# Attention of chosen tokens: value products of four heads in turn, negated scores, x1 in place

**Profile.** One profiled execution on the slowest core, in us unless ns is written; L12 is line 12 of the kernel. 1 busy time (PEld: TensorE's weight loads), 2 busy tenths in 40 slices (PEclk: granted clock), 3 DMA queues, 4 the chain that ended last, 5 costly groups with the idle time before them and its releaser, 6 DMA issues. The chain is left out here.

```text
span 2152.2 us, 72985 instructions
## 1 busy us (share of the span) xinstructions
PE 1952.0 (91%) x32700; PEld 1653.4 (77%) x32700; DVE 1426.0 (66%) x3475; ACT 882.0 (41%) x1504; POOL 152.4 (7%) x187
## 2 busy tenths in 40 slices
PE   4999999999999999999999996179899999987998
PEld 4888888888888888888888885158677777766897
DVE  5676776777766676676676663776577777776222
ACT  3343443443343343443343341225566666654110
POOL 1000000000000000000000001041000000000100
PEclk9999999999999999999999997589899999998999
DMA  3111111111111111111111101146200000004100
GB/s 123 33 32 52 43 32 52 42 33 52 42 32 52 42 32 52 42 32 57 38 32 56 39 22 41 59 125 192 75 11 11 11 17 15 2 1 157 49 11 20
DMA packets 61061, 100.37 MB, mean 47 GB/s; under 512 B 4608, under 2 KB 25104, under 8 KB 60752
## 3 DMA queue, kind: packets, MB, share of 16 engines
q1 hardware_dynamic: 54976, 76.56, 11.7%
q0 software_dynamic: 5776, 19.15, 2.9%
HBM read 51.13 MB, written 27.26 MB: 36 GB/s over the span
## 5 line engine op out<-in xcount | busy, mean ns | idle before, releaser
L330 POOL TENSOR_TENSOR As<-T 128x512 f32<-128x512 f32 x64 | 82.6, 1290 | 1235.8 <-DVE T L599 1235.8
L1869 DVE CUSTOM_DVE_ANT_0 Sm<-Sp,mc 128x1023 f32<-128x1023 f32 x128 | 155.7, 1216 | 15.0 <-PE Sp L1911 7.6
L1773 ACT ACTIVATE Sm<-Sm,mxs 128x1023 f32<-128x1023 f32 x128 | 147.1, 1149 | 36.8 <-DVE mxs L1871 36.7
L384 ACT ACTIVATE Pq<-Pq 128x1024 f32<-128x1024 f32 x64 | 67.9, 1061 | 147.8 <-DVE Pq L574 147.8
L1939 PE MATMUL Op<-PTs,V 128*32 128x128 f32 (+1 forms) x2048 | 126.0, 276 | 0.9 <-DVE PTs L1820 0.9
L1911 PE MATMUL Sp<-KS,QS 128*128 128x512 f32 x256 | 94.8, 453 | 31.4 <-DVE mxs L1871 31.4
L1939 PEld LDWEIGHTS Op<-PTs,V 128*32 128x32 f32 (+1 forms) x2048 | 108.3, 111 | 12.0 <-issue 10.6
L1820 DVE COPY PTs<-Tp 128x512 f32<-128x512 f32 x128 | 88.5, 692 | 41.3 <-PE Tp L1923 41.2
L364 ACT ACTIVATE QT<-proj 128x512 f32<-128x512 f32 x64 | 38.0, 594 | 188.6 <-PE proj L747 188.6
L571 DVE TENSOR_REDUCE mx<-S 128x16 f32<-128x1024 f32 x64 | 78.0, 1219 | 51.8 <-PE S L804 51.7
L348 ACT ACTIVATE DV<-proj 128x512 f32<-128x512 f32 x64 | 38.2, 597 | 177.7 <-PE proj L757 177.7
(11 more groups left out here) (314 smaller groups left out, 4913.0 us busy)
## 6 DMA issues: line engine op xcount, KB each, us to landing
VS<-DV SPq DMA_DIRECT2D x64, 264.0 KB, 4.0
xin<-in_x SPq DMA_DIRECT2D x32, 512.0 KB, 5.8
out_rows<-outt SPq DMA_DIRECT2D x64, 256.0 KB, 2.0
mask_columns<-x1T SPq DMA_DIRECT2D x16, 512.0 KB, 5.5
xs<-in_w SPq DMA_DIRECT2D x16, 512.0 KB, 4.7
QT<-in_wqT SPq DMA_DIRECT2D x1, 1024.0 KB, 10.5
KT<-in_wkT SPq DMA_DIRECT2D x1, 1024.0 KB, 12.7
SQT<-in_wvT SPq DMA_DIRECT2D x1, 1024.0 KB, 14.9
```

Of the source, the lines that this page charges most:

```text
L330: pool.tensor_tensor(As[:, :], T1[:, :], T2[:, :], ALU.add).then_inc(s_as, 1)
L1773: act.activation(Sm[:, h % 4, 0:KC], Sm[:, h % 4, 0:KC], ACT.Exp, bias=mxs[:, h % 4, 1:2], accum_out=rsum[:, b, h:h + 1]).then_inc(s_e, 1)
L1869: link(dve.tensor_tensor_reduce(Sm[:, h % 4, 0:KC], Sp[h % 2][:, 0:KC], mc[:, b, 0:KC], 1.0, -3.0e38, ALU.add, ALU.max, mxs[:, h % 4, 0:1]))
```

**Starting point.**

| | before |
|---|---|
| time, median of 3 | 2153.17 us (2151.97 to 2156.85) |
| profiled execution | 2154.18 us, span 2152.2 us |
| mean granted TensorE clock | 0.967 |
| TensorE busy (matmul) | 1952.0 us, 91% |
| VectorE busy | 1426.0 us, 66% |
| ScalarE busy | 882.0 us, 41% |

**Task.**

```python
def reference(x, ...):                       # x: 8192 rows of 512
    xn = layernorm(x)
    return x + infini_attention(xn, ...) + feed_forward(xn, ...)

def feed_forward(x, ...):                    # 16 heads of 32
    weights = (x @ router_w)[..., 0] + router_b[0]
    k = int(0.125 * s)                       # 1024, kc = 1023
    topv, topi = jax.lax.top_k(weights, k)
    sel_mask = (weights > topv[:, -1][:, None]).astype(x.dtype)
    sel_idx = jnp.sort(topi[:, :kc], axis=1)
    ...
    hn = rmsnorm(x_sel, ln1)
    q = rope(heads(hn @ wq), pos_sel)
    kk = rope(heads(hn @ wk), pos_sel)
    v = heads(hn @ wv)
    sc = jnp.einsum('bhqd,bhkd->bhqk', q, kk) / np.sqrt(hd)
    sc = sc + m_sel[:, None]                 # causal mask of the chosen rows
    a = jax.nn.softmax(sc, axis=-1)
    o = jnp.einsum('bhqk,bhkd->bhqd', a, v).transpose(0, 2, 1, 3).reshape(b, kc, d) @ wo
    x1 = x_sel + o
    x2 = x1 + gelu(rmsnorm(x1, ln2) @ w1) @ w2
    proc = x2 * w_sel[..., None]
    out = zeros_like(x).at[bidx, sel_idx].set(proc)
    return out + x * (1.0 - sel_mask)[..., None]
```

**Modification.** The value products of four heads (`values(t, g, part)`) go through the four quarters of the output partitions in turn, for four key blocks in each of two consecutive steps, and stand ahead of the turn in their step; before, two heads went in turn for all eight key blocks in one step, behind the turn. `PTs` has five places and not four, and a place is free when the four heads of its former owner's group are done. The keys' mask and the query's scale are negated ahead of the stage, so scores come out negated: VectorE takes their minimum, and the exponential takes scale -1 and the minimum itself as bias; the instruction that negated the maximum is gone. x1 is written straight to its place in `xs2` and read from there, without a copy; `h2` shares its memory with `On`.

```diff
--- before.py
+++ after.py
@@ -1412,7 +1412,8 @@
                         act.wait_ge(s_mt, n + 1)
                         if u >= 2 and e == 0:
                             act.wait_ge(s_mw[hh], 16 * (u // 2))
-                        act.activation(mcol[:, hh, e * 512:e * 512 + 512], tb[n % 2][:, :], ACT.Copy).then_inc(s_mc, 1)
+                        act.activation(mcol[:, hh, e * 512:e * 512 + 512], tb[n % 2][:, :], ACT.Copy,
+                                       scale=-1.0).then_inc(s_mc, 1)
 
                 def high_h(t):
                     act.wait_ge(s_ht, t + 1)
@@ -1491,7 +1492,7 @@
                 def turns(n):
                     q = EARLY[n]
                     dve.wait_ge(s_sin, n + 1)
-                    for u, scale in ((0, float(INV)), (1, 1.0)):
+                    for u, scale in ((0, -float(INV)), (1, 1.0)):
                         mark(dve.tensor_scalar(coss[:, u, q, :], cos[:, q, :], scale, None, ALU.mult))
                         mark(dve.tensor_scalar(sins[:, u, q, :], sin[:, q, :], scale, None, ALU.mult))
                         mark(dve.tensor_scalar(nsins[:, u, q, :], sin[:, q, :], -scale, None, ALU.mult))
@@ -1662,15 +1663,15 @@
             qst = sb("qst", [P, H, 4, DK], F32R, c=c2_)
             mc = sb("mc", [P, 2, K], c=c2_)
             Sm = sb("Sm", [P, 4, K], c=c2_)
-            mxs = sb("mxs", [P, 4, 2], c=c2_)
+            least = sb("least", [P, 4], c=c2_)
             rsum = sb("rsum", [P, 2, H], c=c2_)
             rinv = sb("rinv", [P, H], c=c2_)
-            PTs = sb("PTs", [P, 4, Q, P], c=c2_)
+            SLOTS = 5
+            PTs = sb("PTs", [P, SLOTS, Q, P], c=c2_)
             OTs = sb("OTs", [P, G, P], c=c2_)
             On = sb("On", [P, D], c=c2_)
             OnT = sb("OnT", [P, G, P], c=c2_)
-            x1c = sb("x1c", [P, D], c=c2_)
-            h2 = sb("h2", [P, D], c=c2_)
+            h2 = On
             m1 = sb("m1", [P, 1], c=c2_)
             v1 = sb("v1", [P, 1], c=c2_)
             r1 = sb("r1", [P, 1], c=c2_)
@@ -1706,7 +1707,15 @@
             s_x1 = sem("s_x1", c2_)
             s_dv = sem("s_dv", c2_)
             KC = K - 1
-            HP = H // 2
+
+            def slot(t, h):
+                return (t * H + h) % SLOTS
+
+            def read_before(eng, t, h):
+
+                n = t * H + h - SLOTS
+                if n >= 0:
+                    eng.wait_ge(s_pv, n // 4 + 1)
 
             def tile(t):
 
@@ -1741,13 +1750,12 @@
             def _(act):
                 def take_t(t, h):
                     act.wait_ge(s_t, t * (2 * H) + (2 * h + 1))
-                    if t or h >= 2:
-                        act.wait_ge(s_pv, t * HP + h // 2)
-                    act.activation(PTs[:, h % 4, 0:4, :], Tp[0][:, :].rearrange("p (k q) -> p k q", k=4),
+                    read_before(act, t, h)
+                    act.activation(PTs[:, slot(t, h), 0:4, :], Tp[0][:, :].rearrange("p (k q) -> p k q", k=4),
                                    ACT.Copy).then_inc(s_ta, 1)
 
                 def take_o(t, g):
-                    act.wait_ge(s_pv, t * HP + (2 * g + 3))
+                    act.wait_ge(s_pv, t * G + (g + 1))
                     act.activation(OTs[:, g, :], Op[:, 0:P], ACT.Copy).then_inc(s_oc, 1)
 
                 def stack(t):
@@ -1770,8 +1778,8 @@
                 def heads(t, b, before=True, after=True):
                     for h in range(H):
                         act.wait_ge(s_sm, t * H + (h + 2))
-                        act.activation(Sm[:, h % 4, 0:KC], Sm[:, h % 4, 0:KC], ACT.Exp, bias=mxs[:, h % 4, 1:2],
-                                       accum_out=rsum[:, b, h:h + 1]).then_inc(s_e, 1)
+                        act.activation(Sm[:, h % 4, 0:KC], Sm[:, h % 4, 0:KC], ACT.Exp, bias=least[:, h % 4:h % 4 + 1],
+                                       scale=-1.0, accum_out=rsum[:, b, h:h + 1]).then_inc(s_e, 1)
                         if h == 2 and before:
                             take_o(t - 1, G - 1)
                         if h in (6, 10, 14):
@@ -1815,9 +1823,8 @@
 
                 def take_t(t, h):
                     dve.wait_ge(s_t, t * (2 * H) + (2 * h + 2))
-                    if t or h >= 2:
-                        dve.wait_ge(s_pv, t * HP + h // 2)
-                    dve.tensor_copy(PTs[:, h % 4, 4:8, :], Tp[1][:, :].rearrange("p (k q) -> p k q", k=4))\
+                    read_before(dve, t, h)
+                    dve.tensor_copy(PTs[:, slot(t, h), 4:8, :], Tp[1][:, :].rearrange("p (k q) -> p k q", k=4))\
                        .then_inc(s_td, 1)
 
                 def stack(t):
@@ -1839,18 +1846,17 @@
                 def second_norm(t, step):
                     if step == 0:
                         dve.wait_ge(s_wo, t + 1)
-                        link(dve.tensor_tensor(x1c[:, :], Wp[:, :], xs[:, tile(t), :].rearrange("p o d -> p (o d)"),
-                                               ALU.add))
-                        dve.tensor_copy(xs2[:, tile(t), :].rearrange("p o d -> p (o d)"), x1c[:, :]).then_inc(s_xc, 1)
+                        dve.tensor_tensor(xs2[:, t, :], Wp[:, :], xs[:, t, :], ALU.add).then_inc(s_xc, 1)
                     elif step == 1:
-                        link(dve.tensor_tensor_reduce(h2[:, :], x1c[:, :], x1c[:, :], 1.0, 0.0, ALU.mult, ALU.add,
+                        dve.wait_ge(s_xc, t + 1)
+                        link(dve.tensor_tensor_reduce(h2[:, :], xs2[:, t, :], xs2[:, t, :], 1.0, 0.0, ALU.mult, ALU.add,
                                                       m1[:, :]))
                         link(dve.tensor_scalar(v1[:, :], m1[:, :], 1.0 / D, 1e-6, ALU.mult, ALU.add))
                         rsqrt(dve, link, r1[:, :], v1[:, :], t1[:, :], 0)
                     elif step < 4:
                         rsqrt(dve, link, r1[:, :], v1[:, :], t1[:, :], 2, False)
                     else:
-                        dve.scalar_tensor_tensor(out=h2[:, :], in0=x1c[:, :], scalar=r1[:, 0:1], in1=l2[:, :],
+                        dve.scalar_tensor_tensor(out=h2[:, :], in0=xs2[:, t, :], scalar=r1[:, 0:1], in1=l2[:, :],
                                                  op0=ALU.mult, op1=ALU.mult).then_inc(s_h2, 1)
 
                 def keep(q):
@@ -1866,9 +1872,8 @@
 
                             dve.wait_ge(s_t, t * (2 * H) + 2 * (h - 3))
                         alone(dve, s_alone)
-                        link(dve.tensor_tensor_reduce(Sm[:, h % 4, 0:KC], Sp[h % 2][:, 0:KC], mc[:, b, 0:KC], 1.0,
-                                                      -3.0e38, ALU.add, ALU.max, mxs[:, h % 4, 0:1]))
-                        dve.tensor_scalar(mxs[:, h % 4, 1:2], mxs[:, h % 4, 0:1], -1.0, None, ALU.mult)\
+                        dve.tensor_tensor_reduce(Sm[:, h % 4, 0:KC], Sp[h % 2][:, 0:KC], mc[:, b, 0:KC], 1.0,
+                                                 3.0e38, ALU.add, ALU.min, least[:, h % 4:h % 4 + 1])\
                            .then_inc(s_sm, 1)
                         if h > 1:
                             take_t(t, h - 2)
@@ -1924,21 +1929,20 @@
                                            Sm[:, h % 4, k * P:k * P + P], ident[:, :])
                     ins.then_inc(s_t, 1)
 
-                def values(t, pair):
-
-                    g = pair // 2
-                    pe.wait_ge(s_ta, t * H + (2 * pair + 3))
-                    pe.wait_ge(s_td, t * H + (2 * pair + 3))
-                    if pair % 2 == 0:
+                def values(t, g, part):
+
+                    if part == 0:
+                        pe.wait_ge(s_ta, t * H + (4 * g + 5))
+                        pe.wait_ge(s_td, t * H + (4 * g + 5))
                         pe.wait_ge(s_oc, t * G + (g + 1))
-                    for k in range(Q):
+                    for k in range(part * (Q // 2), (part + 1) * (Q // 2)):
                         n = P if k < Q - 1 else P - 1
-                        for e in range(2):
-                            h = 2 * pair + e
-                            j = h % 4
+                        for j in range(4):
+                            h = 4 * g + j
                             ins = pe.matmul(Op[DK * j:DK * j + DK, 0:P], V[0:n, k, h * DK:h * DK + DK],
-                                            PTs[0:n, j, k, :], start=k == 0, stop=k == Q - 1)
-                    ins.then_inc(s_pv, 1)
+                                            PTs[0:n, slot(t, h), k, :], start=k == 0, stop=k == Q - 1)
+                    if part == 1:
+                        ins.then_inc(s_pv, 1)
 
                 def back(t):
                     pe.wait_ge(s_oc, t * G + (G + 1))
@@ -1989,14 +1993,14 @@
                             score(t, h + 2)
                         elif after:
                             score(t + 1, h + 2 - H)
+                        if h % 4 in (1, 2) and h > 2:
+                            values(t, (h - 5) // 4, h % 4 - 1)
+                        elif h in (1, 2) and before:
+                            values(t - 1, G - 1, h - 1)
```

(8 more changed lines are left out.)

**Forecast.** The prediction took TensorE's own work to set the pace in the attention of the chosen tokens. 2153 - 60 (value products) - 3 (shorter way from score to score) + 10 (waiting ahead of the turn) = 2100 us, range 2086 to 2124.

**Effect.** Faster: a run takes 2.5% less time than it did.

| | before | after |
|---|---|---|
| time, median of 4 | 2153.64 us (2151.97 to 2156.85) | 2100.80 us (2099.01 to 2103.52) |
| ratio, 95% interval | | 0.9754 [0.9737, 0.9771] |
| profiled span | 2152.2 us | 2101.8 us |
| first score to first hidden product of the feed-forward part | 1533.1 to 1958.7: 425.6 us | 1536.5 to 1907.7: 371.2 us |
| value products, TensorE busy | 126.0 us | 69.0 us |

The account below looks back on a forecast made before the run.

Parts of the forecast that it names:

- That TensorE sets the pace: Attention of the chosen tokens, about 390 us: TensorE busy 55 of every 60 us, VectorE 44 to 46; about 3.0 us a head.
- The overlap read from another product: Value products: four quarters overlap as in the denominators; 30 ns a pass, 0.93 us saved a pair, 64 pairs, 60 us.
- two quarters already overlap two deep: Value products before the change: 61 ns for 128 columns, where a turned block alone takes about 110 to 120 ns.
- The removed VectorE instruction: Negation on VectorE, 0.15 us a head, 128 heads: mostly hidden; with the x1 copy worth perhaps 3 us where TensorE waits.
- the shorter path to x1: Copy of x1 dropped: mostly hidden, shortens the way from score to score; shares the perhaps 3 us with the negation.
- The waits that a faster TensorE meets: Same attention: VectorE needs 2.1 us a head, under TensorE's 2.5, so does not take over; TensorE's waits may grow a little.
- The 10 us for waiting ahead of the turn: First half of a four needs VectorE's copy of the head before: 0.3 us waiting for each of 32 fours, 10 us lost.

**Why the forecast time was right, and which of its steps were not.**

**The main cause.** The kernel is 53 us faster because the value products of four heads overlap in the four quarters of TensorE's output partitions where only two did. With everything else of the change kept and only the old order put back (two heads, all key blocks), the kernel took 2150.17 us and not 2100.80, 51 us more by the ratios, and TensorE's busy time in these products rose from 69.0 to 125.1 us. Put into the kernel before without the rest of the change's savings, the products of four heads gain 38 us; the further 15 us are about what the small VectorE instruction costs, which goes as well (17 us when it alone is put back).

**That TensorE sets the pace: held, in the kernel after.** TensorE was busy 55 of 60 us in the stage before and still is, with about 18% more matmuls in each stretch. Of the 56.1 us that it loses with the old order, 51 us show in the time. Where the two pairs of a four went through their quarters one pair behind the other, it lost 29.4 us, and 28 us show. It does not hold without the removed instruction: with the products of four heads and that instruction kept, TensorE is busy for 50 to 51 of 60 us and VectorE for as much.

**The overlap read from another product: held, slightly too large.** The forecast took 30 ns for a pass of 128 columns, because passes of 256 columns in four quarters started 57 ns apart in the denominators of the recurrent attention, and so 0.93 us saved for each of 64 groups of 32 passes, 60 us. The groups went from 1.94 to 1.08 us, 0.86 us each; starts are 26 ns apart on average, and the forecast's 1.0 us left out most of the last pass's 0.27 us. The union of the products fell by 57.0 us. Its reading that two quarters already overlap two deep is borne out too: a round of two passes starts 109 ns after the last, as a round of four does now, and as the turns of 128x128 blocks do, one after the other (109 ns between most starts). The passes take 275 ns each, as before (276 ns), and 32 of them fit into 1.08 us.

**The removed VectorE instruction: missed.** The forecast called it mostly hidden, with no measured number for that, and gave it 3 us, together with the shorter path to x1. Putting one such instruction back cost 17 us, and removing it alone from the kernel before gained 12 us. It lasts 0.15 us, 128 times, 19.7 us in all. VectorE was busy only 45 of 60 us, but that did not hide it, as TensorE's next score waits for it. This wait stood in the profile of the kernel before, at 31.4 us, and the small instruction ahead of that release lengthens it: 20.9 us without the instruction in the kernel before, and 34.1 us without against 48.0 us with it in the kernel after.

**The waits that a faster TensorE meets: named, but too small.** The forecast said that TensorE's waits may grow a little, and put no figure on it. With the products of four heads in one step behind the turn, and the small instruction and the copy of x1 kept, the scores' wait for VectorE grew by 20.6 us (31.4 to 52.0), and only 38 us of 62.3 us arrived. In the whole change the removed instruction takes most of that back, and the wait ends at 34.1 us. In the kernel with the fours alone VectorE, which reads the scores from PSUM, is as busy as TensorE: 51.3 and 51.5 us of the 60 us from 1620 us on.

**The 10 us for waiting ahead of the turn: missed.** The forecast charged 0.3 us to each of 32 fours, for which it had no measured number. In the kernel after, the value products wait for ScalarE's copies of turned blocks 5 times, 3.5 us over the whole stage, and no wait is put down to VectorE's copies. With the products put back behind the turn the kernel was 4 to 7 us slower, with intervals that just overlap, and not faster. VectorE's copy for the last head of a four ends 0.10 us or more before the four's first pass, in 30 of the 32 fours while the score ahead of it is still under way; the margin is small.

**Why the sum came out.** Forecast: 60 gained by the products, 3 by the rest, 10 given back. By the runs it is about 57 gained by the products, 17 by the removed instruction and 21 given back, about as much as the scores' wait for VectorE grew by where that instruction was kept (20.6 us). The other parts (the split of a four into halves, the place ahead of the turn, x1 in place) show no gain together beside these. So the time rests on the right mechanism, but that the total agrees within 1 us is luck: the removed instruction was priced 14 us too low, and the cost of the waits 11 us too low and at the wrong place.

**What to carry to other kernels.**

Where a product fills only a part of TensorE's output partitions, count how many parts are in turn and look in the trace for another product of the same kernel with more of them: its spacing of starts, scaled by the columns, was a good price here (half of 57 ns against 26 ns measured). Then ask what the faster engine will wait for. Here 38 of 62 us arrived while VectorE, which releases the score tiles, had one more 0.15 us instruction ahead of each release, and 51 of 56 us in the arrangement without it. That instruction counted already in the kernel before, by 12 us, though VectorE was idle a quarter of the time there. To undo an overlap in a test, check the duration of the group in the trace, as an edit can leave half of it: 1.54 us here, between 1.94 us on two quarters and 1.08 us on four.

**What the runs showed of the hardware that was not expected.**

With half of the overlap taken away, the products of two heads over four key blocks and, behind them in program order, those of the two heads in the other quarters took 1.54 us for 32 passes. The kernel before took 1.94 us for 32 passes on two quarters alone, and the kernel after 1.08 us in four in turn. The last key block has 127 keys, which tells its passes from the others in the trace; the first pair's four of them stand in program order ahead of every pass of the second pair. The passes of one group that had started 0.67 us after its first one (1626.21 us), and those that had started after 0.80 us:

```profile
L1944 PE MATMUL Op<-PTs,V x16: 272/273/298, 1626.2 to 1626.8; 128*32 128x128 f32 x16
...
L1944 PE MATMUL Op<-PTs,V x22: 271/273/298, 1626.2 to 1627.0; 128*32 128x128 f32 x18, 127*32 127x128 f32 x4
```

Of the first sixteen passes to start none has 127 rows, though in program order the thirteenth to the sixteenth have. By the single start times, the first ten are the first pair's, and the second pair's first pass is the eleventh, at 0.47 us; the first pair's other six start at 0.57 us (two) and, with 127 rows, at 0.68, 0.69, 0.79 and 0.80 us. Two of this kernel's 64 groups run into each other; in the other 62 the second pair's first pass starts 0.47 us after the group's first, and in the 31 of them with the last key block the first sixteen passes to start have none of 127 rows.

In the kernels before and after, the first passes of the rounds of one group, one pass of 128 fp32 columns for each quarter in use, start at 0, 133, 242, 352, 461, 570, 679 and 788 ns with two quarters in use, and at 0, 133, 242, 351, 460, 570, 678 and 788 ns with four. The step is 109 ns in the steady stream of both, and two passes share it in the one and four in the other.
